# Smaller batch units and three separately drained rounds of expert tiles in a minGRU and top-1 mixture-of-experts kernel

## What was changed

The units are 1, 1, 2, 2 and 2 batches, and there are three tables: 8 tiles after the third unit (batches 0 to 3), 8 after the fourth (up to batch 5), the others after the last. TensorE, ScalarE and VectorE work on each round by itself: the last pairs of a round are combined and normalized before the first pair of the next. Blank rows are no longer written behind each expert's rows. Each expert's region now begins with 128 blank rows, and an expert's last tile begins at its last row minus 127, so that it ends with the expert's last token and repeats rows of the tile before; repeated rows get the "no token" mark on VectorE and so are not stored. SyncE starts loading W1 up to 12 tiles ahead in the last round.

```diff
-UNITS = [[0], [1, 2], [3, 4], [5, 6, 7]]
+UNITS = [[0], [1], [2, 3], [4, 5], [6, 7]]
-TABLE_UNIT = [2, 3]
-DONE = [0, 12]
+TABLE_UNIT = [2, 3, 4]
+DONE = [0, 8, 16]
-LISTED = [12, MAIN + REST - 12]
+LISTED = [8, 8, MAIN + REST - 16]
+ROUNDS = [(a // 2, b // 2) for a, b in zip(DONE, DONE[1:] + [MAIN])]
+SCORED = [(0, 8), (8, 16), (16, 20), (20, 28), (28, MAIN)]
+AHEAD = 12
...
-            sp.wait_ge(blank_stored, 16)
-            sp.wait_ge(fill_done, 1)
-            for e0 in range(0, E, 4):
-                at = load_values(ENG.SP, fill[0:1, e0:e0 + 4], SPARE - P, ...)
-                for i in range(4):
-                    sp.dma_start(xs_dram[bass.ds(at[i], P), :], blank[:, :]).then_inc(filled, 16)
-            sp.wait_ge(table_done, 2)
-            load_w1(DONE[1])
-            sp.wait_ge(scattered[1], 16 * scatters(1))
-            sp.wait_ge(filled, 16 * E)
-            for i in range(DONE[1], MAIN, 4):
-                load_rows(i)
-                if i + 4 < MAIN:
-                    load_w1(i + 4)
+            for r in range(LAST):
+                sp.wait_ge(table_done, r + 1)
+                for i in range(DONE[r], DONE[r + 1], 4):
+                    load_w1(i)
+                sp.wait_ge(scattered[r], 16 * scatters(r))
+                for i in range(DONE[r], DONE[r + 1], 4):
+                    load_rows(i)
+            sp.wait_ge(table_done, LAST + 1)
+            for i in range(DONE[LAST], DONE[LAST] + AHEAD, 4):
+                load_w1(i)
+            sp.wait_ge(scattered[LAST], 16 * scatters(LAST))
+            sp.wait_ge(blank_stored, 16)
+            load_rows(DONE[LAST])
+            for i in range(DONE[LAST] + 4, MAIN, 4):
+                load_rows(i)
+                if i + AHEAD - 4 < MAIN:
+                    load_w1(i + AHEAD - 4)
...
 # ScalarE (TensorE and VectorE alike: one loop over the pairs becomes one per round)
-            for q in range(PAIRS):
+            for first, end in ROUNDS:
+                copy_xT(first)
+                copy_xT(first + 1)
+                group_gates([a // 2 for a, b in SCORED].index(first))
+                for q in range(first, end):
...
-                if q >= LAG:
-                    normalize2(q - LAG)
-            for q in range(PAIRS - LAG, PAIRS):
-                normalize2(q)
+                    if q >= first + LAG:
+                        normalize2(q - LAG)
+                for q in range(max(first, end - LAG), end):
+                    normalize2(q)
...
 # VectorE, table of the last round: rows repeated by an expert's last tile
+                    nc.vector.scalar_tensor_tensor(out=trow[r][:, :], in0=tlim[:, 0:n], scalar=lim[:, 0:1], in1=toff2[:, 0:n],
+                                                   op0=ALU.add, op1=ALU.min).then_inc(table_done, 1)
+                    nc.vector.tensor_tensor(again[:, 0:n], toff2[:, 0:n], trow[r][:, :], ALU.subtract).then_inc(vc, 1)
+                    nc.vector.tensor_scalar(no_token[:, 0:n], again[:, 0:n], row_no[:, :], float(NO_TOKEN), ALU.is_gt, ALU.mult).then_inc(again_done, 1)
...
+            def forget_repeated(i0, i1):
+                dve.wait_ge(again_done, 1)
+                marks = xg[:, i0:i1, MARK].bitcast(i32)
+                nc.vector.tensor_tensor(marks, marks, no_token[:, i0 - DONE[LAST]:i1 - DONE[LAST]], ALU.bitwise_or)
```

More of the change, by code:

```diff
@@ L11 @@
 NT = N // P
-TG = 3 * TB
+TG = 2 * TB
 SG = 40
@@ L133, in build_mingru_top1_moe @@
         incl = [sb(f"incl{u}", [P, E, 1 + TB * len(b)], f16) for u, b in enumerate(UNITS)]
-        reset = [sb(f"reset{n}", [P, E, 1 + n * TB], f16) for n in (1, 2, 3)]
+        reset = [sb(f"reset{n}", [P, E, 1 + n * TB], f16) for n in (1, 2)]
         cold = sb("cold", [P, S], bf16)
@@ L145, in build_mingru_top1_moe @@
         cnt = sb("cnt", [P, 2, E], i32)
-        fill = sb("fill", [P, E], i32)
         need = sb("need", [P, E])
@@ L155, in build_mingru_top1_moe @@
         toff = sb("toff", [P, max(LISTED)])
+        lim = sb("lim", [P, E + 1])
+        dlim = sb("dlim", [P, E])
+        lprod = sb("lprod", [P, max(LISTED), E])
+        toff2 = sb("toff2", [P, max(LISTED)])
+        again = sb("again", [P, max(LISTED)])
+        no_token = sb("no_token", [P, max(LISTED)], i32)
+        row_no = sb("row_no", [P, 1])
+        tlim = sb("tlim", [P, max(LISTED)])
         tprod = sb("tprod", [P, max(LISTED), E])
-        texp = [sb(f"texp{r}", [P, LISTED[r]], i32) for r in range(2)]
-        trow = [sb(f"trow{r}", [P, LISTED[r]], i32) for r in range(2)]
+        texp = [sb(f"texp{r}", [P, LISTED[r]], i32) for r in range(len(DONE))]
+        trow = [sb(f"trow{r}", [P, LISTED[r]], i32) for r in range(len(DONE))]
         used_rows = sb("used_rows", [P, 1], i32)
@@ L201, in build_mingru_top1_moe @@
         sc = sem("score_chain")
-        scattered = sems("rows_scattered_for_round", 2)
+        scattered = sems("rows_scattered_for_round", len(DONE))
         xg_done, w1_done = sems("expert_rows_loaded", PAIRS), sems("w1_of_pair_loaded", PAIRS)
@@ L232, in rows_of @@
             return load_values(eng_type, trow[r][0:1, i - DONE[r]:i - DONE[r] + n], ROWS - P,
-                               "a listed tile lies in its expert's rows or in the spare ones")
+                               "a listed tile lies in its expert's rows or in those without a token")
         def rest_used(eng_type, eng):
             eng.wait_ge(table_done, LAST + 1)
-            return load_values(eng_type, used_rows[0:1, 0:1], SG * P, "the last tiles are between 20 and 27")[0]
+            return load_values(eng_type, used_rows[0:1, 0:1], SG * P, "the last tiles are between 16 and 23")[0]
         block = ctx.enter_context(nc.Block())
@@ L253, in _ @@
             sp.dma_start(b2[:, :], b2_d.rearrange("e c -> (e c)").partition_broadcast(P)).then_inc(ld_b2, 16)
+            sp.wait_ge(blank_ready, 1)
+            sp.dma_start(xs_dram.rearrange("(e r) c -> r e c", r=REG)[0:P, :, :],
+                         blank[:, :].unsqueeze(1).to_broadcast([P, E, W])).then_inc(blank_stored, 16)
             def load_w1(i):
@@ L266, in scatters @@
                 return sum(TB * len(b) for u, b in enumerate(UNITS) if round_of_unit(u) == r)
-            sp.wait_ge(table_done, 1)
-            for i in range(0, DONE[1], 4):
+            for r in range(LAST):
[7 more added lines that the diff above has]
+            for i in range(DONE[LAST], DONE[LAST] + AHEAD, 4):
                 load_w1(i)
-            sp.wait_ge(scattered[0], 16 * scatters(0))
-            for i in range(0, DONE[1], 4):
+            sp.wait_ge(scattered[LAST], 16 * scatters(LAST))
+            sp.wait_ge(blank_stored, 16)
+            load_rows(DONE[LAST])
+            for i in range(DONE[LAST] + 4, MAIN, 4):
                 load_rows(i)
-            sp.wait_ge(blank_stored, 16)
-            sp.wait_ge(fill_done, 1)
-            for e0 in range(0, E, 4):
-                at = load_values(ENG.SP, fill[0:1, e0:e0 + 4], SPARE - P, "an expert has at most N rows of its REG")
-                for i in range(4):
-                    sp.dma_start(xs_dram[bass.ds(at[i], P), :], blank[:, :]).then_inc(filled, 16)
-            sp.wait_ge(table_done, 2)
-            load_w1(DONE[1])
-            sp.wait_ge(scattered[1], 16 * scatters(1))
-            sp.wait_ge(filled, 16 * E)
-            for i in range(DONE[1], MAIN, 4):
-                load_rows(i)
-                if i + 4 < MAIN:
-                    load_w1(i + 4)
+                if i + AHEAD - 4 < MAIN:
+                    load_w1(i + AHEAD - 4)
             with sp.If(rest_used(ENG.SP, sp) > (MAIN - DONE[LAST]) * P):
@@ L399, in _ @@
             h_part(1)
+            rank(0)
             gates(3)
-            rank(0)
             x_part(2)
@@ L408, in _ @@
             h_part(3)
+            gates(5)
+            rank(2)
             x_part(4)
+            h_part(4)
             gates(6)
-            h_part(4)
-            gates(7)
-            rank(2)
             x_part(5)
             h_part(5)
+            rank(3)
+            gates(7)
             x_part(6)
@@ L419, in _ @@
             h_part(7)
[L420 to L423, removed]
-            for q in range(PAIRS):
[L425 to L432, removed]
+            rank(4)
+            for first, end in ROUNDS:
+                x_transpose(first)
+                x_transpose(first + 1)
+                up(first)
+                for q in range(first, end):
+                    if q + 2 < end:
+                        x_transpose(q + 2)
+                    if q + 1 < end:
+                        up(q + 1)
+                    if q % 2 == 0:
+                        pe.wait_ge(table_done, round_of(2 * q) + 1)
+                        e = experts_of(ENG.PE, 2 * q, 4)
+                    down(q, e[2 * (q % 2):2 * (q % 2) + 2])
             with pe.If(rest_used(ENG.PE, pe) > (MAIN - DONE[LAST]) * P):
@@ L485, in score_gates, with group_gates @@
```

(147 more changed lines are left out.)

14 lines of the change are left out of this document (4 added, 10 removed).

## What the kernel has to compute

```python
k   = einsum('bsd,hd->bsh', x, Wz) + bz
pre = einsum('bsd,hd->bsh', x, Wh) + bh
# in log space: h_t = (1 - sigmoid(k_t)) * h_{t-1} + sigmoid(k_t) * g(pre_t),  h_0 = 0.5
x   = layernorm(x + h)                                   # 4096 tokens x 128
logits = (x @ w_red) @ normalize(wg).T                   # 8 experts
score, idx = max(softmax(logits)), argmax(softmax(logits))
hid = gelu(x @ W1[idx] + b1[idx])                        # 128 -> 256, exact gelu
o   = (hid @ W2[idx] + b2[idx]) * score                  # 256 -> 128
out = layernorm(x + o)
```

## The kernel as it stood

| | before |
|---|---|
| median of 3 runs | 136.47 us (134.87 to 137.65) |
| profiled execution | 135.5 us, span 133.6 us |
| busy: PE / DVE / ACT / GpSimd | 80.5 / 84.4 / 78.6 / 72.3 us |
| row scatters on GpSimd (L602) | 32, 32.6 us busy |
| output scatters on GpSimd (L606) | 36, 36.3 us busy |
| granted TensorE clock, 40 slices | 9999999999779975556998569999999995555555 |

### Its profile

How to read it: one execution, slowest core, us unless ns; L and a number is a source line. 1 busy time by engine, 2 the same in 40 slices (tenths; PEclk the granted TensorE clock), 3 DMA queues, 4 the chain that set the end, 5 groups by cost and what they waited for, 6 DMA issues and landing times.

```text
span 133.6 us, 2528 instructions
## 1 busy us (share of the span) xinstructions
PE 80.5 (60%) x509; PEld 65.8 (49%) x509; DVE 84.4 (63%) x428; ACT 78.6 (59%) x276; POOL 72.3 (54%) x81
## 2 busy tenths in 40 slices
PE   6889989597699000299950899989498940000000
PEld 2438554383298000199950899979488830000000
DVE  0549989993999792021886058989889989910000
ACT  4076798795786385056760179999699971520000
POOL 4040027287777777787100006878787878777720
PEclk9999999999779975556998569999999995555555
DMA  4895781101111598867983757777763111111100
GB/s 123 243 351 156 203 269 45 49 21 58 47 63 42 127 256 242 177 128 213 110 97 102 172 133 208 195 189 236 190 188 87 36 36 48 44 39 56 39 17 0
DMA packets 17055, 16.81 MB, mean 126 GB/s; under 512 B 2796, under 2 KB 14334, under 8 KB 17040
## 3 DMA queue, kind: packets, MB, share of 16 engines
q1 hardware_dynamic: 14432, 11.86, 36.8%
q0 software_dynamic: 2176, 4.35, 9.7%
q10 hardware_dynamic: 432, 0.44, 1.1%
HBM read 11.24 MB, written 5.66 MB: 127 GB/s over the span
## 4 chain that ended last, share of the span: by engine, by line
SPq 23%; PE 14%; issue 13%; DMA 13%; DVE 12%; POOL 11%; ACT 7%; POOLq 1%; DVEq 0%
SPq L263 10%; SPq L258 7%; POOL rows_by_expert L602 6%; POOL out_dram L606 5%; DMA rows_by_expert<-blank 5%; SPq L221 4%; DMA rows_by_expert<-rows,slot 3%; PE token_banks L328 3%; PE gate_banks L313 3%; DMA router_w<-router_w_dram 3%; DMA xg<-rows_by_expert 2%; PE token_banks L334 2%; SPq L280 2%; PE gate_banks L310 2%; ACT rows L472 2%
## 5 line engine op out<-in xcount | busy, mean ns | idle before, releaser
L606 POOL DMA_INDIRECT out_dram<-y,xg x36 | 36.3, 1009 | 27.3 <-ACT y L513 19.4
L602 POOL DMA_INDIRECT rows_by_expert<-rows,slot x32 | 32.6, 1020 | 23.3 <-DVE slot L759 11.2
L513 ACT ACTIVATE y<-y,nmr,rstd 128x128 f32<-128x128 f32 x36 | 15.5, 486 | 5.6 <-DVE nmr L856 5.6
L359 PE MATMUL gate_banks<-cf,xg 128*128 128x128 f32 x18 | 4.4, 336 | 17.4 <-DMA xg<-rows_by_expert 17.4
L864 DVE SCALAR_TENSOR_TENSOR y<-y,score,xg 128x128 f32<-128x128 f32 x36 | 11.7, 348 | 0.3
L506 ACT ACTIVATE hgT<-token_banks,b 128x128 f32<-128x128 f32 x36 | 10.2, 373 | 2.6 <-PE token_banks L370 2.6
L385 PE MATMUL gate_banks<-w,hgT 128*128 x72 | 11.2, 306 | 0.3 <-ACT hgT L506 0.2
L359 PEld LDWEIGHTS gate_banks<-cf,xg 128*128 128x128 f32 x18 | 2.4, 165 | 18.3 <-DMA xg<-rows_by_expert 9.2
L861 DVE TENSOR_TENSOR y<-gate_banks,b 128x128 f32<-128x128 f32 x18 | 5.5, 317 | 9.3 <-PE gate_banks L385 9.3
L370 PE MATMUL token_banks<-xgT,w1x 128*128 128x128 f32 x72 | 11.2, 307 | 0.0
L313 PE MATMUL gate_banks<-xT,gate_w 128*128 128x512 f32 x16 | 9.2, 658 | 3.2 <-ACT keep L465 3.2
(11 more groups left out here) (125 smaller groups left out, 190.0 us busy)
## 6 DMA issues: line engine op xcount, KB each, us to landing
w1x<-w_dram SPq DMA_DIRECT2D x36, 128.0 KB, 2.9
xg<-rows_by_expert SPq DMA_DIRECT2D x36, 68.5 KB, 2.3
xT<-xT_dram SPq DMA_DIRECT2D x7, 256.0 KB, 6.2
out_dram<-y,xg POOLq DMA_INDIRECT x36
rows_by_expert<-blank SPq DMA_DIRECT2D x8, 68.5 KB
b<-b_dram SPq DMA_DIRECT2D x1, 512.0 KB, 7.1
rows_by_expert<-rows,slot POOLq DMA_INDIRECT x32, 2.6
rows_by_expert<-blank SPq DMA_DIRECT2D x1, 479.5 KB, 8.5
```

Source lines behind the costliest of these rows:

```text
L513: nc.scalar.activation(y[:, i, :], y[:, i, :], ACT.Identity, bias=nmr2[:, i:i + 1], scale=rstd2[:, i:i + 1]).then_inc(y_done, 1)
L602: nc.gpsimd.indirect_dma_start(out=xs_dram, out_offset=bass.IndirectOffsetOnAxis(ap=slot[:, t:t + 1], axis=0), in_=rows[:, t, :], in_offse ...
L606: nc.gpsimd.indirect_dma_start(out=out_d, out_offset=bass.IndirectOffsetOnAxis(ap=token_of(i), axis=0), in_=y[:, i, :], in_offset=None, bo ...
```

## Expected

GpSimd, issuing the scatters, was taken as the limit. Last round's first combine at 93 us, first output at 103, 20 outputs of 26 and a 5.9 tail gave a span of 135; forecast 137.5 us, range 132.5 to 142.5.

## On the chip

New time over old: 1.049, so slower.

The changed kernel took 142.75 us, median of 4 runs (141.18 to 143.46), against 135.95 us before (134.87 to 137.65, 4 runs). The ratio is 1.049, interval 1.034 to 1.064: slower by almost 5%. The forecast was 137.5 us with a range to 142.5, "within 2%" being its likeliest case.

A forecast was written before the change was run, and what follows sets the result against it.

The forecast's parts named there:

- within 2%: Whole kernel: the outcome of a time within 2% of the kernel before, chance 0.42.
- first combine at 60 us: End of stage 1: first round needs 16 scatters, not 20, but a routing step and table more; 60 us against 62.79.
- first combine of the last round at 93: Start of the last round: fourth combine at 66.3 us, then restarts and a round of about 16.6 us, giving 93.
- its first output at 103: Last round on GpSimd: its first output comes 9.5 us after its first combine, at 103 us.
- end at 135: End of the run: 20 outputs take 26 us and the tail 5.9, a span of 135 us against 133.6.
- 9 to 11.6: Restart between rounds, fourth combine to next round's first: combine, deviation, four normalizations, copy, up, gelu, down; 9 to 11.6 us.
- the case where the clock is kept and each restart costs 8 us: Strongest opposite case: stage 1 on time, TensorE keeps its clock, restarts cost 8 us, last outputs start at 97, time 132 us.
- slower by over 2%: Whole kernel: the outcome of a time over 2% longer than the kernel before, chance 0.34.

The follow-up runs named there:

- 28 added matmuls: Changed kernel with both drains, TensorE running 28 unused bf16 matmuls of 512 columns in each gap before a round's first up product: 138.76 us, ratio 1.036.

## Afterwards

### Why the prediction was wrong

**The main cause.** The change empties TensorE, ScalarE and VectorE twice in the middle of the stage that feeds GpSimd. Each time the next combine comes 10.7 to 11.9 us after the last one and not 2.1 to 2.5, and GpSimd, which issues the output scatters one at a time 1.29 us apart and ends the run, stands still: 23.9 us in three waits against 16.7 us in one before. The changed kernel with both drains taken out and all else kept ran at 0.971 of the time before (129.32 us), with one drain at about 1.00 (133.11 and 133.94 us), and the kernel before with nothing but the two drains added at 1.057 (141.52 us). The change as a whole measured 1.049.

**What the forecast had right.** It said that GpSimd sets the end, that early outputs would fill its wait but that it would wait again between rounds, and that the end hangs on when the last round's 20 outputs can start. The trace has them start at 109.23 us and run to the end in 31.3 us; I had 32.

**Which step failed.** The sum went through four times: first combine at 60 us, first combine of the last round at 93, its first output at 103, end at 135. Measured in the profiled execution: 62.4, 98.8, 109.2 and 140.5. So the terms were off by +2.4, +3.4, +0.4 and -0.7 us, together the 5.5 us by which the span missed. The mechanism was the one foreseen; what failed is the size of two terms, the first combine and above all the round of four pairs, and within the round the path of the restart.

- A round of four pairs, from first combine to first combine, was taken as 16.6 us and measured 17.6 and 18.8. In it I let three combines pass in 6.3 us, by the 2.1 us between the first two. They took 6.9 (62.40 to 69.30), since from the third on VectorE works on the deviation chain of the pairs before in between. The kernel before had shown this: its fourth combine began 7.2 us behind its first, at 62.79.

```profile
69.98 0.49 DVE L861 TENSOR_TENSOR y<-token_banks,b 128x128 f32<-128x128 f32 x2
```

- From the fourth combine on I used 10.3 us, the middle of 9 to 11.6. It measured 10.7 and then 11.9 (86.92 to 98.81). Up to the next round's first up product both drains took 5.8 to 5.9 us, a little less than the terms for it (5.95 to 6.45, for combine, deviation, norms and copy); what missed is the stretch from there to the combine, for which the 10.3 us leave about 4.1 and which took 4.86 and 6.06. At the second restart the granted clock was 0.50, the lower level of 1.2 GHz, for the whole way to the first combine, after TensorE had done nothing for 7 us. With TensorE kept busy through the gaps the clock was 1.00, 2.4 GHz, and the same stretches shrank to 3.87 and 3.88 us. The Trainium skill, page "TensorE: Matmul & The Clock Gate", Part 1, says that the clock follows how busy the array has recently been; the trace agrees.
- The path of that stretch was also wrong. The sum added up product, gelu and down product; on TensorE two transposes (0.63 us) and the second pair's up product (1.91 us) stand between the two products, and at the low clock they, and not gelu, held the down product back. With the terms at their highest the stretch comes to 5.55 us; at the low clock it took 6.06.
- Two additions were off by less: the terms of the drain at their highest give 12.0 us and not 11.6, and in the case where the clock is kept and each restart costs 8 us the last outputs start at 98 and not 97, which is what its 132 us goes with.
- The first combine was at 62.4 and not 60. Five profiled executions share this first stage, and their first combines came at 60.03, 60.09, 62.40, 62.63 and 63.34 us, so 60 was the best case. In the executions with 62.40 and 62.63, TensorE's first products took twice their time (2.08 us for two against 1.13), and the first row scatter began 2.2 to 2.5 us later than in the others. The one with 63.34 started quickly, but its granted clock was 0.50 between 30 and 35 us, where it was 1.00 in the one with 60.09. What decides between these courses is not shown.

**The range and the chances.** The top of the range, 142.5, missed by 0.25 us. With "slower by over 2%" at 0.34 I gave the outcome too little: the sum held a first stage at its best and steps between pairs at their shortest, and both were more likely to get longer than shorter. The case of a drain of 8 us with the clock kept did not come: even with the clock held at 1.00 a drain was 9.7 us (87.05 to 96.76).

**Where the expected gain went.** It was there and was spent. Eight outputs have gone out by 80.7 us, when before the first one began, and the other parts of the change, without the drains, are worth 3%. But the 16 early outputs bring nothing while the stream behind them is cut: GpSimd had done them by 98.2 us and then waited 11 us for the next. Of this wait a part comes from the second norm being issued five pairs behind its gelu, which puts the first output of the last round 10.4 us behind its first combine; no run changed that distance.

### What to carry to other kernels

When one engine works through a queue of equal pieces and sets the end, count its waits, not the start of its first piece: an earlier start pays only by as much as later waits do not take back. Emptying a software pipeline across several engines costs the whole chain of one item, here combine, deviation, norm, copy, up, gelu and down, less one item's interval, and a fallen TensorE clock on top; in this kernel about 4 us of time for one and 10 to 13 us for two. When such a restart is added up, follow each engine's program order: work of the next item can stand in the way. Split tables and early loads by round, but let the loops on the engines run on across the rounds.

### What was not expected

- TensorE's first products were quick in some profiled executions and slow in others, of kernels that are the same up to that point: quick in five of eight, slow in three. Timeline of TensorE at the start, before and after: start us, duration us of two matmuls.

```profile
6.01 1.12 PE L310 MATMUL gate_banks<-xT,gate_w 128*128 128x512 f32 x2
6.97 1.02 PE L313 MATMUL gate_banks<-xT,gate_w 128*128 128x512 f32 x2
```

```profile
6.26 2.08 PE L319 MATMUL gate_banks<-xT,gate_w 128*128 128x512 f32 x2
8.13 1.92 PE L322 MATMUL gate_banks<-xT,gate_w 128*128 128x512 f32 x2
```

  The page gives a granted clock of 1.00 for these stretches in both kernels, though the durations double. In kernels with the same first stage a slow start puts the first row scatter at 20.5 us and a quick one at 18.0 to 18.3. The Trainium skill, "TensorE: Matmul & The Clock Gate", Part 1, says that how many matmuls run at the low clock at a kernel's start varies from run to run; the rows fit that, but no run here shows the cause.
- The 28 added matmuls of 512 columns took 6.21 us, 0.222 us each, all at the high clock, and cost the other engines nothing that can be seen: in the gap beside them the second norms of four tiles took 1.65 us, as without them.
- Two drains cost more than twice one. One cost 3.8 or 4.6 us over no drain; both cost 0.078 of the time before (1.049 less 0.971), about 10.4 us, and by GpSimd's waits in the profiled executions 13.0 us (23.9 against 10.9). The kernel with no drain has 4.1 us of short waits behind its first output, which the kernels with one drain do not have. So one drain takes the place of waits that were there anyway, and the second has none left to take the place of. This is read from the waits; no run was made to test it.
